# A graph-network, attention and expert block on one core: where TensorE waits for the edge bounds, the one-hots and the projection's statistics

## The chip, the cores and the metric

The kernel runs on one core of a Trainium2 chip. The metric is the device time of one execution in microseconds (us); the median of the runs is compared.

## The reference

1250 rows of 512 float32 are normalised, and three branches start from them. The first is a graph step: for each of 20000 edges, sorted by destination, the source's row is added to the destination's, the sum is divided by the number of edges, multiplied with a 512 x 512 matrix and scaled. The second is a transformer block with eight heads and an attention by exponential features. The third sends each row of the normalised sum, by the value of its first element, through one of eight 512 x 512 matrices.

```
xn = layernorm(x)
agg = segment_sum(xn[src], dst) / max(deg, 1)
gnn = xn + alpha * (agg @ W.T + b)
h = layernorm(xn, g1, be1); q, k, v = split(h @ Wqkv + bqkv)        # 8 heads of 64
q', k' = exp(q @ P - max), exp(k @ P - max)                         # 256 features
kv = sum over n of k' v;  attn = (q' @ kv) / (q' @ sum k')
y = xn + attn @ Wproj + bproj
mix = y + gelu(layernorm(y, g2, be2) @ W1 + b1) @ W2 + b2
x = x + gnn + mix
xl = layernorm(x); bin = number of thresholds below xl[:, 0]
out = x + xl @ FW[bin]
```

## The kernel before, in words

The rows are ten tiles (t) of 125, in three groups of 4, 4 and 2. Large products are split in a high and a low float32r part, and a product is then three matmuls for each of four blocks of the contraction (L1297, `split_product`), twelve in all. All work is written out by hand for five engines. Each engine has its own instruction list and waits for semaphores; TensorE's list sets the order.

The stages on TensorE are: transposes of the edge table and of the normalised rows; ten value products ("v", t); then four pairs of heads p. Each pair has six query and key products ("qk", p, j) and iterations ("it", p, t), t from 0 to 10. An iteration has feature products of tile t ("kf" and "qf"), the attention product of tile t-1 of the pair before (`attend`, 65 columns), the key sum of tile t-1 (L1412) and the transposes of the query features of tile t-1. The last pair's attention follows by itself ("att", t). Then comes the projection: transposes "attT" of tile t, and behind them the product "proj" of tile t-1; then the MLP in three groups ("up", "down"), with transposes "h2T" of the second normalisation ahead of each group; then routing and the expert products.

The graph step is spread over the stages from ("v", 9) to ("att", 1). For each destination tile u there are three pieces j, and `PIECE_AT` says behind which step of the list each stands. A piece visits six edge tiles. POOL gathers their rows in six indirect DMAs (L625) into one half of a ring of twelve; VectorE makes their one-hots (`mask_piece`, L1018); TensorE multiplies (`sum_piece`, L1338 and L1340) and frees the half, for which POOL and the next mask of that half wait (`used_half`). The sums of rows and of degrees lie in the banks AGG (7) and DEG (4); `zero_sum` opens and closes both with a product with zeros (L1347). How many visits the last piece has comes from `bounds`, an edge-range table that VectorE works out at the start (L973 to L994). TensorE waits for `bounds_ready` ahead of the first value product.

`PsumPlan` gives each result its bank ahead of time: `plan.add(key, banks)` takes the next bank in turn out of those named (work is 0 to 3). TensorE waits in `begin` until the bank's former result has been read out.

In an iteration VectorE takes the maxima of "kf" and "qf" (L1113), for which ScalarE's exponentials (L811) wait, then the iteration's mask, the read-out of attention rows (L1075, L1078) and a copy of the query features (L1085). In the projection it takes for each tile the low half of the attention's transpose (L1149), the row sum with the residual (L1169) and in four tiles a weight subtraction (L1175). Behind the last tile of a group it takes the statistics of all its tiles (`statistics`, L889 and L892), and ahead of the last group's the low halves of "h2T" group 0 (`second_rest`, L1158). POOL makes rstd from the statistics, ScalarE the normalised rows. SyncE's loads wait for steps of TensorE: the projection's weights, the rows x and W1 for the last query and key product, W2 and the kept sum for the last "attT".

Of the kernel before, what the change touches and what calls it, by code (L numbers as in the profile page):

```python
# [14 lines left out]
F32 = mybir.dt.float32  # L15
# [42 lines left out]
def build(nc, x, src, dst, alpha, gW, gb, Wqkv, bqkv, Pm, Wp, bp, W1, b1, W2, b2, g1, be1, g2, be2, FW, out):  # L58
    N, D = x.shape
# [83 lines left out]

    def plan_attention(p, t):
        if t % 2:
            plan.add(("att", p, t // 2), (ATT,))

    plan_qk(0, range(6))
    for p in range(PAIRS):
# [18 lines left out]
    for t in range(NT + 1):  # L168
        if t < NT:
            plan.add(("attT", t), work)  # L170
        if t == NT - 1:
            for c in range(C):
                plan.add(("h2T", c, 0), work)
        if t >= 1:
            plan.add(("proj", t - 1), work)
            plan_gnn(("proj", t - 1))
# [127 lines left out]
    bhl = small("bhl", [128, D], F32R)  # L304
    pick = small("pick", [128, 2, T], F32R)
    eps_kv = small("eps_kv", [128, 2 * FC, DH + 1], F32)
    rden = small("rden", [T, 4], F32)
    prmc = small("prmc", [128, 32], F32)
    g1c, be1c, g2c, be2c, bqkc, b1c = (prmc[:, a:b] for a, b in ((0, 4), (4, 8), (8, 12), (12, 16), (16, 24), (24, 32)))
    alc = small("alc", [128, 2], F32)  # L310
# [63 lines left out]
    with ExitStack() as ctx:  # L374
# [327 lines left out]
        def _(sc):  # L702
# [120 lines left out]
            for t in range(NT):  # L823
                bank = filled(sc, ("attT", t))
                if t >= 2:
                    filled(sc, ("proj", t - 2))
                nc.scalar.copy(atth[:, t % 2, :, :], bank[:, 0:C * T].rearrange("p (c t) -> p c t", t=T)
                               ).then_inc(att_high, 1)
                if t:
                    gnn(("proj", t - 1))  # L830
                if 3 <= t < 3 + C:
                    c = t - 3
                    sc.wait_ge(ld["w1"], 16)
                    nc.scalar.copy(w1h[:, c * M:(c + 1) * M], w1s[:, c * M:(c + 1) * M]).then_inc(w1_high, 1)
                if 6 <= t < 9:
                    sc.wait_ge(rstd_ready, 1)
                    for s in ((0,), (1, 2), (3,))[t - 6]:
                        normalise_tile(xn, hn, s)

            def second_rows(g):  # L840
# [37 lines left out]
        def _(ve):  # L878
# [192 lines left out]
            def attention_rows(p, k):  # L1071

                bank = filled(ve, ("att", p, k))
                sums_ = bank[0:T, 0:4 * (DH + 1)].rearrange("p (a e) -> p a e", e=DH + 1)
                link(nc.vector.reciprocal(rden[:, :], sums_[:, :, DH]))  # L1075
                to = attn[p // 2][:, 2 * k:2 * k + 2, p % 2 * 128:p % 2 * 128 + 128].rearrange(
                    "p t (i e) -> p t i e", e=DH)
                read_out(nc.vector.tensor_tensor(  # L1078
                    to, sums_[:, :, 0:DH].rearrange("p (t i) e -> p t i e", i=2),
                    rden[:, :].rearrange("p (t i) -> p t i", i=2).unsqueeze(3).to_broadcast([T, 2, 2, DH]),  # L1080
                    ALU.mult), ("att", p, k))

            def q_features_by_feature(p, t):
# [20 lines left out]
            qk_rest(0, range(6))  # L1104
            for p in range(PAIRS):
                for t in range(NT):
                    for w, name in enumerate(("kf", "qf")):
                        g = 2 * (p * NT + t) + w
                        bank = filled(ve, (name, p, t))
                        if g >= 4:  # L1110
                            q = g - 4
                            evacuated(ve, (("kf", "qf")[q % 2], q // 2 // NT, q // 2 % NT))
                        nc.vector.tensor_reduce(out=nmax[:, g % 4, :],  # L1113
                                                in_=bank[0:T, :].rearrange("p (i f) -> p i f", i=2), op=ALU.max,
                                                axis=AX, negate=True).then_inc(max_ready, 1)
                    masks(("it", p, t))
                    if t >= 1:
                        if p and t % 2 == 0:
                            attention_rows(p - 1, t // 2 - 1)
                        q_features_by_feature(p, t - 1)  # L1120
                    gnn_rows(("it", p, t))
                    if p == PAIRS - 1 and t == 7:
                        ve.wait_ge(wp_high, 1)
                        nc.vector.tensor_tensor(wpl[:, :, :], wps[:, :, :], wph[:, :, :].bitcast(F32),
                                                ALU.subtract).then_inc(wp_split, 1)
                if p < PAIRS - 1:
                    qk_rest(p + 1, range(2))
                masks(("it", p, NT))
                if p:
                    attention_rows(p - 1, NT // 2 - 1)  # L1130
                bank = filled(ve, ("kv", p))
                read_out(nc.vector.tensor_tensor(kv[:, p % 2, :, :],
                                                 bank[:, 0:2 * FC * (DH + 1)].rearrange("p (f e) -> p f e", e=DH + 1),
                                                 eps_kv[:, :, :], ALU.add), ("kv", p))
                q_features_by_feature(p, NT - 1)
                gnn_rows(("it", p, NT))
                if p < PAIRS - 1:
                    qk_rest(p + 1, range(2, 6))
# [24 lines left out]
            for g in range(3):  # L1163
                for t in tiles(g):
                    if t + 1 < NT:
                        attention_rest(t + 1)
                    masks(("proj", t))
                    bank = filled(ve, ("proj", t))
                    read_out(nc.vector.scalar_tensor_tensor(out=xn[:, t, :], in0=xn[:, t, :], scalar=rst[:, 0, t:t + 1],  # L1169
                                                            in1=bank[0:T, :], op0=ALU.mult, op1=ALU.add), ("proj", t))  # L1170
                    gnn_rows(("proj", t))
                    if 4 <= t < 4 + C:
                        c = slice((t - 4) * M, (t - 3) * M)
                        ve.wait_ge(w1_high, t - 3)
                        nc.vector.tensor_tensor(w1l[:, c], w1s[:, c], w1h[:, c].bitcast(F32),  # L1175
                                                ALU.subtract).then_inc(w1_low, 1)
                evacuated(ve, ("proj", tiles(g)[-1]))
                if g == 2:
                    second_rest(0)
                statistics(xn, g)  # L1180

            def sum_rows(t):
                nc.vector.scalar_tensor_tensor(out=acc[:, t, :], in0=xn[:, t, :], scalar=nm2[:, t:t + 1],
# [95 lines left out]
        def _(pe):  # L1279
# [39 lines left out]
                for c in range(C):  # L1319
                    transposes(("hT", c, j), [hn[:, t, c * 128:(c + 1) * 128] for t in tiles(j)], T, 128)  # L1320

            pe.wait_ge(bounds_ready, 1)
            turn = [pe.alloc_register(f"pe_turn{h}") for h in range(HALVES)]
            landed = [pe.alloc_register(f"pe_landed{h}") for h in range(HALVES)]
            for h in range(HALVES):
# [1 line left out]
                pe.reg_mov(landed[h], 0)  # L1327
                pe.sem_inc(used_half[h], 1)

            def sum_piece(u, h):  # L1330

                pe.reg_add(turn[h], turn[h], 1)
                pe.reg_add(landed[h], landed[h], 16)
                pe.wait_ge(oh_ready[h], turn[h])
                for b in range(h * VISITS, (h + 1) * VISITS):
                    pe.wait_ge(got[b], landed[h])
                    for k in range(2):
                        nc.tensor.matmul(P[AGG][0:T, :], oh[:, b, :], ring[0:T, b, k * D:(k + 1) * D], start=False,  # L1338
                                         stop=False, skip_group_check=True)
                    ins = nc.tensor.matmul(P[DEG][0:T, 0:1], oh[:, b, :], one16[:, 0:1], start=False, stop=False,  # L1340
                                           skip_group_check=True)
                ins.then_inc(used_half[h], 1)

            def zero_sum(key, width, first):

                bank = begin(key) if first else P[plan.order[key][1]]
                ins = nc.tensor.matmul(bank[0:T, 0:width], iota[:, 0:T], zero16[:, 0:1].to_broadcast([T, width]),  # L1347
                                       start=first, stop=not first, skip_group_check=True)
                if not first:
                    ins.then_inc(psum_filled, 1)  # L1350

            def gnn(place_):

# [7 lines left out]
                    transposes(("aggT", u), [agg[:, c * 128:(c + 1) * 128] for c in range(C)], T, 128)  # L1361
                for u, j in pieces_at(place_):
                    h = (PIECES * u + j) % HALVES
                    if j == 0:
                        zero_sum(("agg", u), D, True)
                        zero_sum(("deg", u), 1, True)
                    if j < PIECES - 1:
                        sum_piece(u, h)
                    else:
                        count = pe.value_load(bounds[u:u + 1, 1:2], min_val=1, max_val=STEPS)  # L1370
                        with pe.Fori(0, count) as _i:
                            sum_piece(u, h)
                        zero_sum(("agg", u), D, False)
                        zero_sum(("deg", u), 1, False)

            pe.wait_ge(wv_split, 1)
            for j in range(3):
# [87 lines left out]
            for t in range(NT + 1):  # L1465
                if t < NT:
                    if t % 2 == 0:
                        evacuated(pe, ("att", PAIRS - 1, t // 2))
                    transposes(("attT", t), [attn[c // 2][:, t, c % 2 * 128:c % 2 * 128 + 128] for c in range(C)],
                               T, 128)  # L1470
                if t == NT - 1:
                    pe.wait_ge(normed, NT + tiles(0)[-1] + 1)
                    for c in range(C):
                        transposes(("h2T", c, 0), [hn[:, s, c * 128:(c + 1) * 128] for s in tiles(0)], T, 128)
# [103 lines left out]
```

## Time and profile before

| | |
|---|---|
| median of three runs | 676.2 us (676.11 to 677.06) |
| the profiled execution | 673.89 us |
| its span, first to last instruction | 672.1 us |
| mean granted TensorE clock | 0.945 |
| busy: PE, DVE, ACT, POOL | 581.2, 307.2, 204.3, 245.5 us |
| DMA | 96.04 MB, mean 143 GB/s |

PE is TensorE, DVE VectorE, ACT ScalarE, SP SyncE. Busy time counts instructions at work, idle time is what lies between them, and the trace puts each idle time down to the semaphore that ended it. A granted clock of 1 is 2.4 GHz, of 0.5 it is 1.2 GHz. The profiled execution took 2.3 us less than the median of the runs; sums in the text are of its trace.

### The profile page before, as it was taken

The numbers are of one execution on the slowest core, as the hardware profiler recorded it, in microseconds if no ns is written. First come the engines' busy times: TensorE is split into PE (matmuls) and PEld (weight loads), VectorE is DVE, ScalarE is ACT, GpSimd is POOL, SyncE is SP. The second block draws the span as 40 slices with busy tenths as digits, with TensorE's granted clock in tenths as the row PEclk, the third lists the DMA queues.
The fourth block names the chain that finished last, engine by engine and source line by source line (L and its number), as shares of the span: only waits on it lengthen the run. The fifth ranks groups of instructions, "written<-read, shape, count | busy, mean of one in ns | idle before, by whom it ended". The sixth has DMA issues, their size and how long they took to land. (4 is left out here: it accounts for less than half of the span.)

```text
span 672.1 us, 8887 instructions
## 1 busy us (share of the span) xinstructions
PE 581.2 (86%) x3220; PEld 452.5 (67%) x3220; DVE 307.2 (46%) x586; ACT 204.3 (30%) x382; POOL 245.5 (37%) x312
## 2 busy tenths in 40 slices
PE   2439989998899998999979989997999999917994
PEld 1428767776788866887759687776788888703442
DVE  5972445535354344553436362265682634250111
ACT  2950224432433332333223320146340241201110
POOL 3215164646465654465626350011000101024772
PEclk9959999999999998999979999698999999966998
DMA  8476064656465664565689630007200063664651
GB/s 230 175 227 176 18 170 140 167 147 172 132 175 158 177 173 117 144 180 153 167 223 325 209 95 15 1 1 222 58 0 1 0 205 105 236 228 154 194 184 62
DMA packets 35946, 96.04 MB, mean 143 GB/s; under 512 B 5166, under 2 KB 5406, under 8 KB 35778
## 3 DMA queue, kind: packets, MB, share of 16 engines
q0 software_dynamic: 17520, 56.58, 28.7%
q1 hardware_dynamic: 18383, 38.89, 18.9%
q8 instruction: 27, 0.44, 0.3%
q14 instruction: 16, 0.13, 0.1%
HBM read 82.64 MB, written 13.65 MB: 143 GB/s over the span
## 5 line engine op out<-in xcount | busy, mean ns | idle before, releaser
L625 POOL DMA_INDIRECT ring<-x_rows,idx x180 | 177.4, 985 | 69.6 <-issue 45.7
L1338 PE MATMUL bank<-ring,oh 125*125 125x512 f16 x360 | 97.0, 408 | 18.1 <-DVE oh L1018 17.6
L811 ACT ACTIVATE ering<-bank,nmax 125x256 f32<-125x256 f32 x160 | 62.6, 476 | 103.0 <-DVE nmax L1113 61.1
L1113 DVE TENSOR_REDUCE nmax<-bank 125x2 f32<-125x512 f32 x80 | 51.3, 684 | 56.7 <-PE bank L1289 56.6
L659 POOL TENSOR_SCALAR tmp<-mv 125x4 f32<-125x4 f32 (+1 forms) x6 | 1.5, 249 | 180.4 <-DVE mv L892 180.4
L1338 PEld LDWEIGHTS bank<-ring,oh 125*125 125x125 f16 x360 | 36.6, 142 | 36.4 <-DVE oh L1018 21.5
L1289 PE MATMUL bank<-fw,yT 128*128 x104 | 48.8, 616 | 0.8 <-issue 0.7
L620 POOL COPY idx<-icol 128x6 int32 x30 | 5.6, 188 | 118.7 <-PE bank L1340 96.7
L1289 PE MATMUL bank<-kv,eqT 128*125 128x65 f32 x320 | 42.4, 281 | 2.2 <-DVE attn L1078 2.2
L1289 PEld LDWEIGHTS bank<-kv,eqT 128*125 128x125 f32 x320 | 41.0, 201 | 3.3 <-DVE attn L1078 2.7
L1412 PE MATMUL bank<-v,ering 125*128 125x65 f32 x320 | 41.9, 274 | 0.7 <-ACT ering L811 0.7
L1412 PEld LDWEIGHTS bank<-v,ering 125*128 125x128 f32 x320 | 39.0, 192 | 1.1 <-issue 1.0
L1098 DVE SCALAR_TENSOR_TENSOR qT<-bank,prmc,qT 64x500 fp32r<-64x500 f32 (+1 forms) x24 | 15.6, 650 | 47.9 <-ACT qT L788 47.7
L1289 PE MATMUL bank<-gwT,aggT 128*125 128x512 f32 x80 | 36.4, 598 | 0.4 <-ACT aggT L720 0.4
L1085 DVE COPY eqT<-bank 128x500 f32<-128x500 f32 x40 | 27.0, 676 | 19.9 <-PE bank L1305 19.9
L1340 PEld LDWEIGHTS bank<-one,oh 125*125 125x125 f16 x180 | 25.4, 141 | 15.4 <-issue 1.9
L860 ACT ACTIVATE gf<-bank,prmc 128x500 f32<-128x500 f32 (+1 forms) x24 | 14.4, 609 | 70.4 <-PE bank L1297 70.4
L1297 PE MATMUL bank<-hTh,wqkh 128*128 128x500 f32 (+1 forms) x96 | 35.6, 371 | 0.0
L1297 PE MATMUL bank<-h2h,w1h 128*128 128x500 f32 (+1 forms) x96 | 33.9, 353 | 1.6 <-DVE h2l L1158 1.6
L1289 PEld LDWEIGHTS bank<-fw,yT 128*128 128x128 f32 x104 | 19.6, 198 | 21.7 <-issue 21.7
L1297 PE MATMUL bank<-hTl,wqkh 128*128 128x500 f32 (+1 forms) x96 | 33.9, 353 | 0.0
L1297 PE MATMUL bank<-hTh,wqkl 128*128 128x500 f32 (+1 forms) x96 | 33.8, 352 | 0.0
(223 smaller groups left out, 1224.0 us busy)
## 6 DMA issues: line engine op xcount, KB each, us to landing
fw<-in_L_ffn_W SPq DMA_DIRECT2D x3, 1024.0 KB, 7.8
fw<-in_L_ffn_W SPq DMA_DIRECT2D x1, 3072.0 KB, 13.7
ring<-x_rows,idx POOLq DMA_INDIRECT x180, 3.7
gst<-in_x SPq DMA_DIRECT2D x10, 224.0 KB
acc_kept<-gst SPq DMA_DIRECT2D x10, 224.0 KB
acc<-acc_kept SPq DMA_DIRECT2D x1, 2240.0 KB
wqk<-in_L_mix_Wqkv SPq DMA_DIRECT2D x1, 2048.0 KB, 10.0
w1s<-in_L_mix_W SPq DMA_DIRECT2D x1, 2048.0 KB, 25.3
```

Source lines behind the costliest of these rows:

```text
L620: nc.gpsimd.tensor_copy(idx[:, h * VISITS:(h + 1) * VISITS], icol[:, bass.ds(tile_, VISITS)]).then_inc(idx_set, 1)
L625: gp.indirect_dma_start(out=ring[:, b, :].bitcast(F32), out_offset=None, in_=d_x16, in_offset=bass.IndirectOffsetOnAxis(ap=idx[:, b:b + 1] ...
L811: e = nc.scalar.activation(ering[:, 2 * (t % 2) + w, i * NF:(i + 1) * NF], bank[0:T, i * NF:(i + 1) * NF], ACT.Exp, bias=nmax[:, g % 4, i: ...
L860: read_out(nc.scalar.activation(gf[:, m, 0:cn], bank[:, 0:cn], ACT.Gelu, bias=b1c[:, m:m + 1]), ("up", n, m))
L1085: read_out(nc.vector.tensor_copy(eqT[:, :, t * T:(t + 1) * T], bank[:, 0:2 * FC * T].rearrange("p (f t) -> p f t", t=T)), ("qT", p, t))
L1098: ins = nc.vector.scalar_tensor_tensor(out=qkT[w][o, i, c0:c0 + cn], in0=bank[r, 0:cn], scalar=bqkc[r, w * C + p:w * C + p + 1], in1=qkT[w ...
L1113: nc.vector.tensor_reduce(out=nmax[:, g % 4, :], in_=bank[0:T, :].rearrange("p (i f) -> p i f", i=2), op=ALU.max, axis=AX, negate=True).th ...
L1289: ins = nc.tensor.matmul(out_, a, b, start=(n == 0), stop=(n == len(pairs) - 1))
L1297: ins = nc.tensor.matmul(out_, a, b, start=(start and i + j == 0), stop=(stop and 3 * i + j == n - 1))
L1338: nc.tensor.matmul(P[AGG][0:T, :], oh[:, b, :], ring[0:T, b, k * D:(k + 1) * D], start=False, stop=False, skip_group_check=True)
L1340: ins = nc.tensor.matmul(P[DEG][0:T, 0:1], oh[:, b, :], one16[:, 0:1], start=False, stop=False, skip_group_check=True)
L1412: ins = nc.tensor.matmul(P[bank_][:, a * (DH + 1):(a + 1) * (DH + 1)], ering[:, 2 * (t % 2), a * 128:(a + 1) * 128], v65[:, t, 2 * p + i, ...
```

## The change

TensorE's wait for the bounds moves to its first piece. The mask of an iteration moves ahead of the maxima. The first product of a sum opens it (`start`), and the closing zero product has one column in both banks. The last pair's attention takes its banks out of the four of `work`; the reciprocals have two places. In the projection "h2T" of group 0 moves one tile ahead and takes the banks 4 to 7, the second normalisation's four rows come two in each of two tiles, the statistics instruction stands behind each tile's row sum, and the low halves of "h2T" behind tile 8. What is left of `statistics` at the end of a group is the aggregation.

```
     def plan_attention(p, t):
         if t % 2:
-            plan.add(("att", p, t // 2), (ATT,))
+            plan.add(("att", p, t // 2), (ATT,) if p < PAIRS - 1 else work)
...
-        if t == NT - 1:
+        if t == NT - 2:
             for c in range(C):
-                plan.add(("h2T", c, 0), work)
+                plan.add(("h2T", c, 0), (4, 5, 6, 7))
...
-                if 6 <= t < 9:
+                if 6 <= t < 8:
                     sc.wait_ge(rstd_ready, 1)
-                    for s in ((0,), (1, 2), (3,))[t - 6]:
+                    for s in ((0, 1), (2, 3))[t - 6]:
                         normalise_tile(xn, hn, s)
...
-                link(nc.vector.reciprocal(rden[:, :], sums_[:, :, DH]))
+                link(nc.vector.reciprocal(rden[:, k % 2, :], sums_[:, :, DH]))
...
                 for t in range(NT):
+                    masks(("it", p, t))
                     for w, name in enumerate(("kf", "qf")):
...
-                    masks(("it", p, t))
                     if t >= 1:
...
                                                             in1=bank[0:T, :], op0=ALU.mult, op1=ALU.add), ("proj", t))
+                    evacuated(ve, ("proj", t))
+                    link(nc.vector.bn_stats(st[:, t, :], xn[:, t, :]))
                     gnn_rows(("proj", t))
...
-                evacuated(ve, ("proj", tiles(g)[-1]))
-                if g == 2:
-                    second_rest(0)
-                statistics(xn, g)
+                    if t == NT - 2:
+                        second_rest(0)
+                for t in tiles(g):
+                    ins = nc.vector.bn_aggr(mv[:, t, :], st[:, t, :])
+                ins.then_inc(stats, 1)
...
-            pe.wait_ge(bounds_ready, 1)
...
-            def sum_piece(u, h):
+            def sum_piece(u, h, first=False):
...
+                    opens = first and b == h * VISITS
                     for k in range(2):
-                        nc.tensor.matmul(P[AGG][0:T, :], oh[:, b, :], ring[0:T, b, k * D:(k + 1) * D], start=False,
-                                         stop=False, skip_group_check=True)
-                    ins = nc.tensor.matmul(P[DEG][0:T, 0:1], oh[:, b, :], one16[:, 0:1], start=False, stop=False,
+                        nc.tensor.matmul(P[AGG][0:T, :], oh[:, b, :], ring[0:T, b, k * D:(k + 1) * D],
+                                         start=opens and k == 0, stop=False, skip_group_check=True)
+                    ins = nc.tensor.matmul(P[DEG][0:T, 0:1], oh[:, b, :], one16[:, 0:1], start=opens, stop=False,
...
-            def zero_sum(key, width, first):
-
-                bank = begin(key) if first else P[plan.order[key][1]]
-                ins = nc.tensor.matmul(bank[0:T, 0:width], iota[:, 0:T], zero16[:, 0:1].to_broadcast([T, width]),
-                                       start=first, stop=not first, skip_group_check=True)
-                if not first:
-                    ins.then_inc(psum_filled, 1)
+            def end_sum(key):
+
+                nc.tensor.matmul(P[plan.order[key][1]][0:T, 0:1], iota[:, 0:T], zero16[:, 0:1], start=False, stop=True,
+                                 skip_group_check=True).then_inc(psum_filled, 1)
...
+                    if u == 0 and j == 0:
+                        pe.wait_ge(bounds_ready, 1)
                     if j == 0:
-                        zero_sum(("agg", u), D, True)
-                        zero_sum(("deg", u), 1, True)
+                        begin(("agg", u))
+                        begin(("deg", u))
                     if j < PIECES - 1:
-                        sum_piece(u, h)
+                        sum_piece(u, h, j == 0)
...
-                        zero_sum(("agg", u), D, False)
-                        zero_sum(("deg", u), 1, False)
+                        end_sum(("agg", u))
+                        end_sum(("deg", u))
```

## Rows read from the trace of the kernel before

**Rows 1.** The page, part 1: busy us (share of the span), instructions of each engine
```profile
PE 581.2 (86%) x3220; PEld 452.5 (67%) x3220; DVE 307.2 (46%) x586; ACT 204.3 (30%) x382; POOL 245.5 (37%) x312
```
**Rows 2.** Waits of PE: line waited for: us in total, times, longest
```profile
PE bank L1338 <- DVE oh L1018: 17.6, 13, 3.2
...
PE bank L1305 <- DVE attl L1149: 3.6, 1, 3.6
PE bank L1289 <- DVE attn L1078: 2.2, 3, 0.7
PE bank L1297 <- DVE h2l L1158: 1.6, 1, 1.6
```
**Rows 3.** Timeline, value products: start, us, engine, line, operation [idle before <-releaser]
```profile
27.58 2.44 DVE L948 TENSOR_TENSOR hTl<-hTf,hTh 128x500 fp32r<-128x500 f32 x4
...
44.93 0.76 PE L1297 MATMUL bank<-wvh,hTh 128*125 128x512 f32 x1 [16.47 <-DVE bounds L994]
...
47.38 0.12 DVE L1057 MEMSET v<- 125x80 f32 x1 [1.36 <-DMA residual_rows<-bhl]
...
49.74 0.69 DVE L1061 TENSOR_TENSOR v<-bank,bvb 125x512 f32<-125x512 f32 x1 [2.23 <-PE bank L1297]
...
58.09 0.69 DVE L1061 TENSOR_TENSOR v<-bank,bvb 125x512 f32<-125x512 f32 x1 [2.09 <-PE bank L1297]
```
**Rows 4.** Timeline, first products of the six pieces that waited for one-hots inside iterations
```profile
121.10 0.65 PE L1338 MATMUL bank<-ring,oh 125*125 125x512 f16 x2 [0.58 <-DVE oh L1018]
...
129.51 0.65 PE L1338 MATMUL bank<-ring,oh 125*125 125x512 f16 x2 [0.73 <-DVE oh L1018]
...
144.22 0.65 PE L1338 MATMUL bank<-ring,oh 125*125 125x512 f16 x2 [0.44 <-DVE oh L1018]
...
178.34 0.65 PE L1338 MATMUL bank<-ring,oh 125*125 125x512 f16 x2 [1.72 <-DVE oh L1018]
...
346.40 1.11 PE L1338 MATMUL bank<-ring,oh 125*125 125x512 f16 x2 [3.17 <-DVE oh L1018]
...
394.53 0.65 PE L1338 MATMUL bank<-ring,oh 125*125 125x512 f16 x2 [1.97 <-DVE oh L1018]
```
**Rows 5.** Timeline of VectorE ahead of the last of these
```profile
390.11 2.28 DVE L1124 TENSOR_TENSOR wpl<-wps,wph 128x2048 fp32r<-128x2048 f32 x1
...
392.31 1.28 DVE L1113 TENSOR_REDUCE nmax<-bank 125x2 f32<-125x512 f32 x2
```
**Rows 6.** DMA queues 350 to 360, then 360 to 372; the last gather, its landing time
```profile
q1 hardware_dynamic: 1079, 2.18, 106.5%
...
q0 software_dynamic: 824, 2.73, 57.5%
q1 hardware_dynamic: 621, 2.09, 44.4%
...
359.74 0.95 POOL L625 DMA_INDIRECT ring<-x_rows,idx  x1 [0.30 <-issue]
...
DMA to landing us min/median/max: 11.3/11.3/11.3
```
**Rows 7.** Chain that ended last: start, us, what; closing, opening, and one visit
```profile
371.70 0.28 PE bank L1347 x2
...
383.12 0.22 PE bank L1347 x2
383.34 0.49 PE bank L1338 x2
```
**Rows 8.** Timeline, the last pair's attention; chain, the first projection
```profile
414.36 1.96 PE L1289 MATMUL bank<-kv,eqT 128*125 128x65 f32 x16 [0.73 <-DVE attn L1078]
...
421.13 3.62 PE L1289 MATMUL bank<-kv,eqT 128*125 128x65 f32 x16 [0.74 <-DVE attn L1078]
...
427.75 4.35 PE bank L1297 x12
```
**Rows 9.** Groups by line: busy us, mean ns | idle us before <-releaser
```profile
L1169 DVE SCALAR_TENSOR_TENSOR x<-x,rst,bank 125x512 f32<-125x512 f32 x10 | 7.5, 746 | 19.9 <-PE bank L1297 19.9
```

More of the change, by code:

```diff
@@ L306, in build @@
     eps_kv = small("eps_kv", [128, 2 * FC, DH + 1], F32)
-    rden = small("rden", [T, 4], F32)
+    rden = small("rden", [T, 2, 4], F32)
     prmc = small("prmc", [128, 32], F32)
@@ L1079, in attention_rows @@
                     to, sums_[:, :, 0:DH].rearrange("p (t i) e -> p t i e", i=2),
-                    rden[:, :].rearrange("p (t i) -> p t i", i=2).unsqueeze(3).to_broadcast([T, 2, 2, DH]),
+                    rden[:, k % 2, :].rearrange("p (t i) -> p t i", i=2).unsqueeze(3).to_broadcast([T, 2, 2, DH]),
                     ALU.mult), ("att", p, k))
@@ L1470, in _ @@
                                T, 128)
-                if t == NT - 1:
+                if t == NT - 2:
                     pe.wait_ge(normed, NT + tiles(0)[-1] + 1)
```

## The prediction

> **What bounds the kernel now.** I read four views in this order: busy time, the waits of TensorE, the order in time around each wait, and the DMA's share of the one crowded stretch. The first says that TensorE computes for 86% of the span while nothing else is past half [rows 1]. What can be won is therefore TensorE's idle time, its redundant matmuls, and the stretches in which it runs at 1.2 GHz instead of 2.4. The second gives names to the idle time that this change is near: 17.6 us for one-hots, 3.6 us and 1.6 us in the projection, 2.2 us in the last pair's attention [rows 2]; with the 16.5 us behind the edge bounds [rows 3] they are 41.5 us. The reader should see that no DMA and no POOL instruction is among them: POOL's 180 gathers run behind TensorE, and become a matter only where something else fills the DMA engines [rows 6].
>
> **Part 1, the bounds.** TensorE's first value product starts at 44.93 after 16.47 us idle, released by the bounds. What it really needs is there at 30.0: the low halves of the first four row tiles (27.58 + 2.44) [rows 3]. So the wait can go, but not all of its time is won. The value products write four banks (0 to 3) in turn, and VectorE empties the first of them only after its own list of bounds, biases and a fill of ones at 47.38. Before this fill it waits for DMAs that depend on the bias rows and not on TensorE. So VectorE's first evacuation moves to about 47.5, is 0.69 long, and the fifth product may start at about 48.25. Four products fit ahead of it: one takes 2.78 us in the steady state ((58.09 - 49.74)/3), the first after the idle time took 4.81 (44.93 to 49.74) [rows 3], and two of them still wait for ScalarE to empty their banks, which I put at 38. Before, the fifth started at about 58.05. The gain is 58.05 - 48.25 = 9.8 us, less 2.0 us (4.81 - 2.78) if TensorE comes out of the new idle time at half clock again. It will have stood idle for three to five microseconds ahead of the fifth product, so I take the loss: **7.8 us**, ends 5.8 (slow for twice as long) and 9.8. The gathers for the first two pieces still start when the bounds are known, and TensorE reaches its first piece nearly 9 us after the first six have landed.
>
> **Part 2, one-hots at the head of an iteration.** VectorE's order in an iteration is now two maxima (1.28 us), then the mask (0.94). With the mask first it is ready 1.28 us earlier, as long as VectorE was not idle for its own sake. It gains at most the whole wait or 1.28 us, whichever is less. The waits inside iterations are 0.58, 0.73, 0.44, 1.72, 3.17 and 1.97 [rows 4]. The last follows a 2.28 us subtraction on VectorE (390.11) that the maxima queue behind (392.31) [rows 5]; the mask will queue behind it as well, and gains its 1.28. Gain: 0.58 + 0.73 + 0.44 + 1.28 + 1.28 = **4.3 us**, ends 3 and 5, without the 3.17, which part 2b takes. What waits of the 17.6 us is left lies at the query and key products, where the diff moves nothing. The price is that the maxima, and the exponentials behind them, come up to 0.94 us later in 19 iterations. They are covered: behind each mask TensorE has a piece of six visits at 0.49 us [rows 7], 2.9 us, before the next iteration wants these exponentials. A mask now also waits for its half of the ring ahead of the maxima; that half was freed by the piece before the last.
>
> **Part 2b, the one wait that is not won.** At 346.40 TensorE comes out of the 3.17 us at half clock: the first visit shows 1.11 where the others show 0.65 [rows 4], and the whole piece takes twice its six visits of 0.49 [rows 7], some 2.9 us more. The mask moved ahead would give 1.3 + 2.9 = 4.2 us at this place. But here the DMA engines are full. The last product of the queries and keys has released 5 MB of rows and weights from SyncE's queue. Between 350 and 360 all traffic is of that queue, at 106% of what the engines have, though the six gathers of this piece had been issued, the last of them at 359.74 and the first some 6 us earlier; from 360 to 372 both queues move [rows 6]. The last one takes 11.3 us to land, at 371.0, where 3.7 us is the page's median for all; the pair that closes the sum stands right behind its visit, at 371.70 [rows 7]. So TensorE already takes the last visits of this piece as they land. So I hold the end of that piece where it is, relative to the loads: **0 us**, ends -1.5 (its waits cost clock) and +4.2 (earlier gathers get in earlier).
>
> The Trainium skill speaks against that reading ("DMA: Bandwidth & Descriptors", section "Queues, rings and completion order"): an engine goes round between the queues that have work, packet by packet. By that rule gathers issued 4 us earlier would share from then on, and the sum would be 4.2 us better. The row of 350 to 360 disagrees with the rule, that of 360 to 372 agrees.
>
> **Part 3, sums opened by their first product.** A pair of zeroing matmuls costs 0.22 to 0.28 us where it stands in the chain; two products and the one-column count take 0.49 [rows 7]. Ten opening pairs go; three of them stand in front of a one-hot wait that stays or of the DMA wait, so seven count: 7 x 0.24 = 1.7. Ten closing pairs lose their 512 columns and keep two one-column matmuls, about 0.06 each: 10 x (0.27 - 0.12) = 1.5. Together **3.2 us**, ends 1.5 and 4.7 (all twenty pairs at 0.24). No cover hides it: TensorE's own time is the path.
>
> **Part 4, the last pair's attention on four banks.** Three waits of 0.73 for VectorE's read-out go: 2.2 us [rows 2]. The doubled reciprocal tile costs nothing. TensorE's clock falls in this stretch: sixteen attention products take 1.96 us at 414.36 and 3.62 at 421.13, and the first projection takes 4.35 [rows 8] against 2.78, the time of twelve such matmuls in the value products [rows 3]. The loss is (3.62 - 1.96) + (4.35 - 2.78) = 3.2, and about as much again over the pair of tiles at 417 (1.4) and the transposes and bias product (0.8): 5.4 us. It came after two of these waits, but also after many 65-column products, and I can't tell which of the two took the clock down. Ends 0 and 5.4; I take 3.5, nearer the upper, since such products alternate with other work all through the pairs without a fall. Part 4: **5.7 us**.
>
> **Part 5, the projection.** Now four tiles' statistics come together and hold back the next low half; the fourth group of transposes of the second normalisation needs the bank behind it: 3.6 us. After the last tile the first MLP product waits 1.6 us for its low halves [rows 2]. The transposes now have banks of their own (4 to 7), stand one tile earlier, and their low halves are made between the last two tiles. **5.2 us**, ends 3 and 7. The cost is one statistics instruction of 0.68 us in each tile's turn on VectorE instead of four at once. It is hidden: in the ten tiles VectorE waited 19.9 us for projections [rows 9], and takes 6.8. The tightest are those with a weight subtraction too, with about 0.3 us left. The w2 and acc loads are released by the last attention transpose, now a few us closer to their use; they have ScalarE's rows and activations ahead of it as cover. Everything behind the first MLP product moves as it is.
>
> **Sum.** 7.8 + 4.3 + 0 + 3.2 + 5.7 + 5.2 = 26.2 us. Against the profiled execution's own 673.89 (span 672.1 and 1.8 around it) that is 647.7. The median of the runs is 2.3 above the profiled one, so the forecast is 676.2 - 26.2 = **650.0 us**.
>
> **The rivals.**
> (a) Everything opens: the gathers get through and the clock stays up in the attention: 650.0 - 4.2 - 1.9 = 643.9. For it: both queues move after 360. Against it: the ten microseconds before.
> (b) The freed time at the start does not arrive, because TensorE waits as long at the banks: 650.0 + 7.8 = 657.8. For it: the first evacuation does not move. Against it: four products then lie behind instead of ahead.
> (c) Slower: a mask at the head blocks VectorE until its half of the ring is free, and maxima and exponentials stand behind it, so TensorE waits for the exponentials. If the whole 2.95 us of a piece were passed on in each of the 19 iterations it would be 56 us, and the time 706. It decides from 26.2/19 = 1.4 us each. Against it: a half is free as soon as the last but one piece is summed, an iteration or more earlier; and the delay it leaves otherwise, 0.94 us, would not suffice even uncovered.
> (d) The tile by tile statistics hold up the projection as much as the groups did, and the clock stays down: 650.0 + 5.2 + 3.5 = 658.7.
>
> **How the numbers follow.** Forecast 0.62; (a) 0.16; (b) 0.08; (d) 0.09; (c) 0.03; and 0.02 that the parts cancel to nothing. The unknown costs span 643 to 657; with (a) and (b) taken in the range is 642.5 to 658. Faster by over 0.2% (1.4 us, what a measurement of this kernel can tell) 0.95, same 0.02, slower 0.03.
>
> **What would show it.** TensorE's first value product at about 30 and its fifth near 48, with a wait for VectorE's evacuation between them; no one-hot waits inside iterations but two of about 1.8 and 0.7 us; a wait for the gathers of three to four microseconds in the third piece of the last pair; no waits for the attention's read-out and at most a short stretch at half clock there; four groups of transposes without a gap in the projection. The prediction is wrong if value products start at 44 still, if exponentials show up among TensorE's waits, or if the time from the first MLP product to the end is not what it was.

## The result and the profile after

The changed kernel takes 641.38 us, the median of four runs (640.75 to 644.2), against 676.36 for the kernel before (676.11 to 677.06). The ratio is 0.949 (0.946 to 0.952): 35.0 us less, where 26.2 were forecast. The direction was right, the size was not, and the time lies 1.1 us below the range. The profiled execution took 640.75 us, span 638.9, so in the traces the difference is 33.2 us (672.1 to 638.9). The other 1.8 us lie between executions: the profiled one of before was 2.5 us faster than this median (2.3 us faster than the 676.2 that the forecast went by), that of the changed kernel 0.6 us [rows 1 to 9 are of the profiled one].

TensorE is busy for 568.7 us of the shorter span, and nothing else came near it (page of the changed kernel, busy us and share):

```profile
PE 568.7 (89%) x3200; PEld 443.6 (69%) x3200; DVE 307.9 (48%) x586; ACT 204.8 (32%) x382; POOL 247.0 (39%) x312
```

TensorE's waits in the changed kernel (line waited for: us in total, times, longest), to be set beside [rows 2]:

```profile
PE bank L1341 <- DVE oh L1018: 12.3, 9, 2.6
...
PE bank L1300 <- DVE v L1061: 4.0, 1, 4.0
PE bank L1480 <- DVE attl L1149: 2.5, 3, 1.4
PE bank L1300 <- DVE hTl L948: 1.6, 1, 1.6
PE bank L1341 <- DMA ring<-x_rows,idx: 1.4, 2, 0.8
```

The waits for the bounds, for the attention's read-out (DVE attn) and for the MLP's low halves (DVE h2l) are gone. One-hots fell from 17.6 to 12.3 us. New are 4.0 us for VectorE's evacuation of the value products, 1.6 us for the low halves ahead of them, and a 1.4 us wait in the projection. The wait for gathers is not new. It grew from 0.6 to 1.4 us; the kernel before has one such wait, in the third piece of the last pair's iterations:

```profile
371.05 0.65 PE L1338 MATMUL bank<-ring,oh 125*125 125x512 f16 x2 [0.58 <-DMA ring<-x_rows,idx]
```

The places in order of time, from the timeline of the changed kernel:

```profile
29.77 0.76 PE L1300 MATMUL bank<-wvh,hTh 128*125 128x512 f32 x1 [1.61 <-DVE hTl L948]
...
47.84 0.76 PE L1300 MATMUL bank<-wvh,hTh 128*125 128x512 f32 x1 [4.00 <-DVE v L1061]
...
165.96 0.65 PE L1341 MATMUL bank<-ring,oh 125*125 125x512 f16 x2 [0.74 <-DVE oh L1018]
...
330.57 0.65 PE L1341 MATMUL bank<-ring,oh 125*125 125x512 f16 x2 [2.08 <-DVE oh L1018]
...
351.70 0.65 PE L1341 MATMUL bank<-ring,oh 125*125 125x512 f16 x2 [0.68 <-DMA ring<-x_rows,idx]
353.12 0.64 PE L1341 MATMUL bank<-ring,oh 125*125 125x512 f16 x2 [0.76 <-DMA ring<-x_rows,idx]
...
374.91 0.65 PE L1341 MATMUL bank<-ring,oh 125*125 125x512 f16 x2 [0.72 <-DVE oh L1018]
```

The rows that wait for oh answer [rows 4]: inside iterations three one-hot waits are left. The 3.17 at half clock became 2.08 at full clock, with 0.65 for the first visit, in this execution (the section on the clock below).

How far the changed kernel leads at the same piece of work, worked out from starts in the two timelines:

| place | before | after | lead | step |
|---|---|---|---|---|
| first query and key product | 79.51 | 71.72 | 7.8 | 7.8 |
| piece at ("qk", 3, 2) | 328.77 | 314.42 | 14.35 | 6.6 |
| piece at ("it", 3, 6) | 383.20 | 364.85 | 18.35 | 4.0 |
| piece at ("it", 3, 10) | 402.84 | 383.21 | 19.6 | 1.3 |
| first projection's bias product | 426.96 | 400.89 | 26.1 | 6.4 |
| first MLP product | 471.96 | 438.52 | 33.4 | 7.4 |
| end of the span | 672.1 | 638.9 | 33.2 | -0.2 |

### The profile page after: what moved, and what is told of

It reads as the page before. It is cut to its first block and busy times, and to the rows that moved or that the text cites. A ratio compares the mean times of both kernels' runs of the same rounds, so it can differ in the third digit from the quotient of the medians.

```text
span 638.9 us, 8861 instructions
## 1 busy us (share of the span) xinstructions
PE 568.7 (89%) x3200; PEld 443.6 (69%) x3200; DVE 307.9 (48%) x586; ACT 204.8 (32%) x382; POOL 247.0 (39%) x312
## 5 line engine op out<-in xcount | busy, mean ns | idle before, releaser
L625 POOL DMA_INDIRECT ring<-x_rows,idx x180 | 179.3, 996 | 69.6 <-issue 45.7
L1341 PE MATMUL bank<-ring,oh 125*125 125x512 f16 x360 | 93.8, 398 | 13.8 <-DVE oh L1018 12.3
L1292 PE MATMUL bank<-kv,eqT 128*125 128x65 f32 x320 | 38.7, 268 | 0.0
L1292 PEld LDWEIGHTS bank<-kv,eqT 128*125 128x125 f32 x320 | 37.8, 188 | 0.6 <-issue 0.5
L1278 DVE TENSOR_TENSOR res<-bank,res 128x512 f32<-128x512 f32 x13 | 9.0, 692 | 53.3 <-PE bank L1292 53.3
```

Source lines behind the costliest of these rows:

```text
L625: gp.indirect_dma_start(out=ring[:, b, :].bitcast(F32), out_offset=None, in_=d_x16, in_offset=bass.IndirectOffsetOnAxis(ap=idx[:, b:b + 1] ...
L1292: ins = nc.tensor.matmul(out_, a, b, start=(n == 0), stop=(n == len(pairs) - 1))
```

## The experiments

Four kernels undo one part of the change each, one undoes the projection's part, and two do one part alone on the kernel before. Two ask about the gathers, one repeats the changed kernel, and two try for more. All are timed in rounds beside the kernel before, whose medians in the three jobs were 677.05, 675.59 and 676.48.

**The bounds back (u_bounds).**

```
+            pe.wait_ge(bounds_ready, 1)
             turn = [pe.alloc_register(f"pe_turn{h}") for h in range(HALVES)]
...
-                    if u == 0 and j == 0:
-                        pe.wait_ge(bounds_ready, 1)
```

> The changed kernel with TensorE's wait for the edge bounds back ahead of the first value product. The changed kernel takes 641.4 us. The sum's own term is 7.8 us: fifth value product back from about 48 to 58, first product slow after 15 us idle. So 649.2. Rival, the restart at 48 costs nothing there: 651.2. If nothing else in the kernel was waiting for the later gathers, no other wait changes.

Measured: 648.69 us (646.82 to 652.64), 7.3 slower. The part is what the sum said, within the scatter.

**The mask behind the maxima again (u_mask).**

```
                 for t in range(NT):
-                    masks(("it", p, t))
                     for w, name in enumerate(("kf", "qf")):
...
+                    masks(("it", p, t))
                     if t >= 1:
```

> The changed kernel with the mask back behind the maxima. Theory A (the prediction's): 4.3 us slower, 645.7, since the third piece of the last pair ends with its gathers anyway. Theory B (the two traces): the wait at the first piece of the last pair goes back from 2.1 to 3.2, the clock falls to a half for some 7 us there (3 us), and the wait for the gathers (1.4 us in the changed kernel) shrinks by 0.9: 4.3 + 1.1 + 3.0 - 0.9 = 7.5 slower, 648.9.

Measured: 650.22 us (647.91 to 652.84), 8.8 slower. The forecast's 4.3 falls. TensorE's waits in this kernel:

```profile
PE bank L1341 <- DVE oh L1018: 18.3, 13, 3.4
...
PE bank L1341 <- DMA ring<-x_rows,idx: 0.8, 1, 0.8
```

Waits for one-hots are 6.0 us more, waits for gathers 0.6 less. The spans differ by 9.9 (648.8 to 638.9). TensorE's named waits thus account for 5.4 of the 9.9; the other 4.5 are slow matmuls and other shifts behind the waits: in this execution the clock was down from about 244 to 252 and from 384 to 388, and not where I had named it. There, from the piece at ("qk", 3, 2) to that at ("it", 3, 6), this kernel took 51.0 us, the changed kernel 50.4 and the kernel before 54.4. The medians show the price of a later mask, but this trace does not show it paid at the place that theory B named.

**Sums opened and closed by zeros again (u_sums).**

```
-                        begin(("agg", u))
-                        begin(("deg", u))
+                        zero_sum(("agg", u), D, True)
+                        zero_sum(("deg", u), 1, True)
...
-                        end_sum(("agg", u))
-                        end_sum(("deg", u))
+                        zero_sum(("agg", u), D, False)
+                        zero_sum(("deg", u), 1, False)
```

> The changed kernel with both sums opened and closed by products with zeros as before. The prediction's term: 3.2 us, 644.6. Rival: between the value products and the last pair the traces show some 1.2 us more gain than the terms of masks and sums together; if that is the sums', it is 4.4 us, 645.8, near the upper end of 4.7.

Measured: 644.14 us (643.32 to 644.66), 2.8 slower, nearer the forecast's 3.2 than the rival's 4.4. The ratios' intervals of the two kernels overlap, so the medians alone don't decide. The traces do: beside the changed kernel this one falls back by 0.4 us at a tile's opening and closing, 3.0 us in all by the last piece, and in two tiles, where a one-hot wait covers it, by less than 0.2.

**One bank for the last pair's attention again (u_att).**

```
-            plan.add(("att", p, t // 2), (ATT,) if p < PAIRS - 1 else work)
+            plan.add(("att", p, t // 2), (ATT,))
```

> The changed kernel with the last pair's attention on one bank again. Theory A (the read-out waits took the clock down): three waits of 0.73 come back and with them half clock for over 10 us, 2.2 + 5.4 = 7.6 us, 649.0. Theory B (it was the narrow products, and the changed kernel kept the clock for another reason): 2.2 us alone, 643.6, granted clock 1.0 over the attention.

Measured: 647.99 us (646.57 to 651.1), 6.6 slower. Stretches of this kernel around its attention (busy us of each engine, then the granted clock, DMA share, GB/s):

```profile
384.00:392.00 8.00, 8.00 (x68) 6.96 (x67) 3.57 (x9) 1.83 (x5) 0.39 (x3) 1.00 0.02 6
392.00:409.00 17.00, 14.80 (x81) 12.40 (x80) 3.18 (x9) 0.58 (x1) 0.00 (x0) 0.79 0.05 16
```

The same attention in the kernel before, in the changed kernel, and in the kernel before with four banks alone (the next but one experiment), one fence each:

```profile
407.00:425.00 18.00, 15.79 (x89) 13.40 (x88) 3.36 (x10) 0.57 (x1) 0.00 (x0) 0.79 0.05 15
```
```profile
395.00:401.00 6.00, 5.05 (x47) 4.82 (x47) 2.66 (x8) 1.05 (x2) 0.00 (x0) 1.00 0.01 3
```
```profile
400.00:426.00 26.00, 25.05 (x179) 21.02 (x179) 9.96 (x24) 4.06 (x9) 0.00 (x0) 1.00 0.04 11
```

With the waits the mean clock is 0.79, without them 1.00, and the products are the same. The waits took the clock down, not the narrow products alone. (The profiled execution of u_att is the slowest of its five, and also waits 2.8 us for gathers, where the changed kernel waits 1.4.)

**The projection as before (u_proj).** The edits of the diff in `plan`, ScalarE's normalisation, VectorE's statistics and TensorE's "h2T" are taken back.

```
-                    evacuated(ve, ("proj", t))
-                    link(nc.vector.bn_stats(st[:, t, :], xn[:, t, :]))
...
+                evacuated(ve, ("proj", tiles(g)[-1]))
+                if g == 2:
+                    second_rest(0)
+                statistics(xn, g)
...
-                if t == NT - 2:
+                if t == NT - 1:
                     pe.wait_ge(normed, NT + tiles(0)[-1] + 1)
```

> The changed kernel with the projection's statistics in groups, the second normalisation's transposes one tile later on banks 0 to 3 and their low halves behind the last tile. The prediction's term: 5.2 us, 646.6. The two traces, from the first projection's bias product to the first MLP product, less the half clock at its start: 5.5, plus up to 1.7 if the half clock after the long wait comes back as well.

Measured: 647.53 us (646.63 to 648.96), 6.2 slower, between the term and the term with its half clock.

**The mask alone (o_mask) and the four banks alone (o_att), each on the kernel before.** The edits are those of the diff.

> The kernel before with one edit: the mask of an iteration ahead of the maxima. Theory A (only the waits count, and the third piece of the last pair ends with its gathers): 4.3 us faster, 672. Theory B (the same edit taken out of the changed kernel cost 8.8 us, of which 6 us were waits and the rest half clock behind them): 6 to 9 us faster, 668 to 670, and the last pair's third piece ends over 2 us earlier against the loads.

Measured: 667.06 us (665.3 to 669.01) beside 676.48, 9.4 faster (ratio 0.987, 0.984 to 0.989), just above theory B. At the place I had held at nothing, this kernel shows:

```profile
341.52 0.65 PE L1338 MATMUL bank<-ring,oh 125*125 125x512 f16 x2 [1.85 <-DVE oh L1018]
...
361.60 0.59 PE L1338 MATMUL bank<-ring,oh 125*125 125x512 f16 x2
```

No gather is among its waits, and from the piece at ("qk", 3, 2) to that at ("it", 3, 6) its lead over the kernel before grows from 3.6 to 7.1 us. So 3.5 of the 7.1 us between the two spans (672.1 and 665.0) come from the place priced at 0: 1.3 of the wait, 1.3 of half clock (it fell here too, behind the first visits, but for a shorter time) and 0.9 at the piece that no longer waits for a gather. The four iterations (0, 4), (0, 6), (0, 9) and (1, 0) give 0.8, 1.0, 0.6 and 1.2 us, against 0.58, 0.73, 0.44 and 1.28 in the sum, and (3, 8) gives 1.24.

> The kernel before with one edit: the last pair's attention takes its banks from four, with two places for the reciprocals. Taken out of the changed kernel it cost 6.6 us. If the three waits are what brings the clock down in that stage, and not the width of the products, the clock stays at 1.0 there, attention and first projection take 7.6 us less: 668.6. If the clock falls all the same: 2.2 us, 674.

Measured: 668.27 us (665.52 to 669.85), 8.2 faster (ratio 0.988, 0.986 to 0.990), with the clock at 1.00 (above).

**What holds the gathers: W1 first (w1_first), x rows later (x_later).**

```
+            sp.dma_start(w1s[:, :].rearrange("p (c n) -> p c n", n=M),
+                         W1.rearrange("(c p) n -> p c n", p=128)).then_inc(ld["w1"], 16)
             for g, (t0_, tn) in enumerate(GROUPS):
                 by_rows(xn[:, t0_:t0_ + tn, :], tile_rows(x, t0_, tn), ld["xn"])
-            sp.dma_start(w1s[:, :]...
```

> The changed kernel with W1's load ahead of the loads of x rows on SyncE's queue. Asks what holds the gathers of the third piece of the last pair for some 8 us. Theory A (transfers of x rows hold them, W1's don't): the gathers move while W1 moves and land within 4 to 7 us of issue, the piece waits for none of them, 1.4 us faster, 640.0; the fifth piece's gathers are held instead. Theory B (any backlog of SyncE's queue holds them until it is nearly gone): same landing times and same time.

Measured: 641.82 us (639.52 to 645.51), no change that this scatter could show, though no gather is among TensorE's waits. DMA queues of this kernel, 334 to 338, while the first of the six gathers (issued from 335.4 to 341.7) waited (packets, MB, time of the packets as a share of 16 engines' span):

```profile
q1 hardware_dynamic: 395, 1.59, 101.4%
```

POOL's queue moved nothing here either, and what did move was SyncE's loads. The six gathers' times to land, in this kernel and in the changed one:

```profile
DMA to landing us min/median/max: 8.3/9.2/9.4
```
```profile
DMA to landing us min/median/max: 9.6/9.9/12.0
```

Theory A expected 4 to 7 and falls. Theory B's "same landing times" doesn't hold to the end either: the last gather landed 2.6 us sooner, and the stretch from the piece at ("qk", 3, 2) to that at ("it", 3, 6) took 48.7 us for 50.4. So the order of the loads does matter a little to these gathers; in the median it is lost in the scatter.

```
+            filled(sp, ("qf", PAIRS - 1, 5))
             for g, (t0_, tn) in enumerate(GROUPS):
                 by_rows(xn[:, t0_:t0_ + tn, :], tile_rows(x, t0_, tn), ld["xn"])
```

> The changed kernel with the loads of x rows and of W1 asked for only when the sixth iteration's query features of the last pair are filled (some 20 us later). The third piece's gathers then land in 3.7 us and its waits for them (0.68 and 0.76) go: 640.0. The later pieces take the crowding: if their gathers are held 8 us too, pieces 27 to 29 have 9 us or more to spare by the trace and wait for nothing. Rival: a later piece waits as long, same time.

Measured: 657.18 us (656.45 to 659.33), 15.8 slower. For the gathers the first half of the expectation came: without SyncE's loads beside them the third piece's six landed in 3.5 us (window 334 to 341.9), and TensorE waited for none:

```profile
ring<-x_rows,idx POOLq DMA_INDIRECT x6, 3.5
```

This is the experiment that shows SyncE's loads to be what holds them. But the expectation had left out who else is on SyncE's list. The residual rows of tile 9 are loaded behind these loads, and ScalarE, which scales them inside an iteration, stood still for them; TensorE waited for its exponentials. ScalarE's waits in this kernel, 340 to 400:

```profile
ACT gst L726 <- DMA gst<-in_x: 23.9, 1, 23.9
```

TensorE's waits in it:

```profile
PE bank L1293 <- ACT ering L812: 16.0, 2, 15.5
```

**The changed kernel once more (after_again).**

> The changed kernel once more beside the others, to see how far its time and that of the kernel before scatter from job to job: 641.4 within 1.5 us; a ratio of 0.949 within 0.003.

Measured: 640.79 us (638.47 to 641.25), ratio 0.947 (0.945 to 0.949).

**More of the same: masks of the query and key products one product earlier (qk_ahead), and that with W1 first (qk_w1).**

```
+            masks(("qk", 0, 0))
             qk_rest(0, range(6))
...
-                    masks(("qk", p, j))
+                    if j + 1 < len(qk_groups):
+                        masks(("qk", p, j + 1))
                     ve.wait_ge(q_high, p * len(qk_groups) + j + 1)
...
                 if p < PAIRS - 1:
+                    masks(("qk", p + 1, 0))
                     qk_rest(p + 1, range(2))
```

> The changed kernel with each mask that stands at a query and key product made one product earlier on VectorE. The six waits there are 1.28, 1.24, 1.22, 1.24, 2.56 and 1.22 us = 8.8, and 1.7 us at half clock follow the longest. If these waits are VectorE's order alone, all go: 10.5 us faster, 630.9, unless the halves of the ring are not free yet. Rival: the gathers or the release of the ring become the bound, half of it, 636.

Measured: 629.76 us (627.9 to 631.82), ratio 0.932 (0.928 to 0.936), 11.6 us below the changed kernel. Of the 12.3 us of one-hot waits three waits, 3.5 us, are left, and none for gathers:

```profile
PE bank L1344 <- DVE oh L1018: 3.5, 3, 2.1
```

> Masks at the query and key products one product earlier, which by itself took 629.8, together with W1's load ahead of the x rows. The third piece of the last pair then waits for no gather: in the kernel without the second edit that wait was gone already (no gather among TensorE's waits), so no further gain is expected from the sum of waits: 629.8 within 1.5 us. Rival: the gathers were still what ended that piece, 1 us faster.

Measured: 629.11 us (627.39 to 630.11), the same within the scatter. This version and the one above are faster than both kernels.

## Why the prediction was wrong in size

By its own steps, the forecast beside what taking the part out of the changed kernel, or doing it alone on the one before, measured (us):

| part | forecast | measured |
|---|---|---|
| 1, bounds | 7.8 | 7.3 (out) |
| 2 and 2b, mask | 4.3 + 0 | 8.8 (out), 9.4 (alone) |
| 3, sums | 3.2 | 2.8 (out) |
| 4, attention | 5.7 | 6.6 (out), 8.2 (alone) |
| 5, projection | 5.2 | 6.2 (out) |
| all | 26.2 | 35.0; the five taken out add up to 31.7 |

The kernels with a part taken out ran in other jobs than the changed kernel. Measured by how far each still leads the kernel before of its own job, the five are 6.6, 8.2, 2.1, 5.9 and 6.9, together 29.7. Each number of the last column is therefore good to about 1 us.

**Part 1 held.** The first value product started at 29.77 (forecast 30.0), the fifth at 47.84 (48.25), behind a new wait of 4.00 for VectorE, at half clock. The step is 7.8 us. The gathers of the first pieces were there in time.

**Part 2 held for the waits it named**, within 0.3 us each, and the price of later maxima was indeed covered: TensorE's waits for exponentials are what they were (0.7 and 0.4 us).

**Part 2b is the step that failed.** The forecast put this term at 0, because it held the end of the third piece fixed relative to SyncE's loads. That this end hangs on the gathers was right: the piece's last visit waited 0.58 us for one in the kernel before (the row at 371.05 above, which the prediction overlooked when it found no DMA among the waits), and 0.76 us in the changed kernel. But the gathers don't land at a fixed time behind the loads. Landing time of the last one in the changed kernel:

```profile
DMA to landing us min/median/max: 12.0/12.0/12.0
```

It was issued at 341.08, that is 13.5 us after the first load (327.59), where the kernel before issued it 17.6 us after (359.74 and 342.11) and waited 11.3 [rows 6]. Issued 4.1 us earlier, it landed 3.4 us earlier (25.5 against 28.9 us after the first load). In the trace of o_mask it landed 25.3 us after. In the other eight traces with this order of loads it landed 25.1 to 27.6 us after, in none as late as in the kernel before. The earlier issue is not all of it: in the five traces that issue it at the same 13.5 us it landed anywhere between 25.1 and 27.3.

What the wrong hold cost: the mask part measured 8.8 and 9.4 us in the medians where 4.3 were forecast. In the profiled pair the place gives 4.0 us (0.2 of them the opened sum's): 1.1 of the wait and 3.0 of half clock, less 0.5 at the gathers; o_mask alone gives 3.5. That this comes so near the +4.2 given as the term's upper end is in part luck of these executions. The second profile of the changed kernel waited 2.3 us for gathers and took half clock behind them, so its lead over the kernel before grows by only 2.2 us there; and the kernel with the mask put back loses only 0.6 us there to the changed kernel, since its clock stayed up. So that the end moves is shown, and that the mask is worth 4 to 5 us more than its five named waits; how much of this is regularly won at this place, and how much as half clock elsewhere, stays open.

I read "nothing moves before 360" as a time that belongs to the loads. The times from issue to landing of the next pieces (11.3 us, then less) were at hand, and 13.5 + 11.3 = 24.8 would have been the nearer estimate.

The rule I had set against it (the Trainium skill, "DMA: Bandwidth & Descriptors", section "Queues, rings and completion order": an engine takes packets from the queues that have work in turn) gave the better sum. But the traces don't show that sharing in the first microseconds after the issue: in the changed kernel, from 334 to 340, with gathers issued from 334.8 on, the only traffic is again SyncE's queue's:

```profile
q1 hardware_dynamic: 732, 1.42, 106.9%
```

No view shows when the work of a gather enters its queue, so this doesn't tell whether the rule fails or the queue was still empty.

**Part 3 held.** In the timelines a tile gives 0.4 us, and less than 0.2 where a wait covers it: 3.0 us up to the last piece.

**Part 4 was sized too low by discounting the clock.** 2.2 us of waits and 5.4 us of half clock were counted, and 3.5 of the 5.4 taken. In both directions the clock follows the waits; the whole 7.6 came, and the measured values lie around it (6.6 and 8.2).

**Part 5 came to 6.2** for 5.2: the half clock behind the 3.6 us wait had been left out (the first projection products behind it, from 463.64 on, show 0.63 us where later ones show 0.39). The statistics were hidden but for one new wait of 1.37 us for a low half, which on VectorE stands behind a tile's statistics (0.69) and weight subtraction (1.22); the prediction had given these tiles a margin of 0.3.

**What stays open.** The parts taken out one by one make 31.7 us (29.7 beside each job's own kernel before) and the whole is 35.0, and medians of one kernel differ by up to 1.5 us between jobs. Some of the rest may be half clock that more than one part prevents; no run separates that. The conversion from the trace to the medians added a part: 33.2 us in the spans, 35.0 in the medians, and the forecast had applied a trace's sum to a median that lay 2.3 us higher than its trace.

**Of the signs named ahead**: value products at 30 and 48 with a wait between, no read-out waits, the clock at 1.0 in the attention, four gapless groups of transposes, and an unchanged time from the first MLP product to the end (200.1 and 200.4 us) came. Three one-hot waits are left in iterations (0.74, 2.08, 0.72), where I had named two of about 1.8 and 0.7; the sum itself left the third. The wait for gathers was 1.4 us, not three to four. Rivals (b), (c) and (d) fell; (a), "everything opens", was nearest, at 643.9; its gathers landed earlier and its clock stayed up in the attention, though the gathers still came a little late.

## What to carry to other kernels

Where one engine computes for nine tenths of the span, each wait of it that is another engine's order, and not another engine's work, can be taken for the price of moving an instruction. Ask of each: what did the waiting engine's supplier do just before, and did that have to come first; this paid three times here (mask before maxima, mask before the query's read-out, statistics by tile). And price such a wait with the slow matmuls that often follow it. Price a crowded queue by the time from issue to landing, with a margin: that time ran from 10.1 to 13.8 us for the last gather of the same piece in the eleven traces with the same order of loads.

## What the runs showed of the hardware that I had not expected

**The clock falls at a wait in one execution and not in the next.** The same kernel, profiled twice, has the same 2.56 us wait at the piece behind ("qk", 2, 4). In the first the next visit takes 1.01, in the second 0.65, and the first loses 1.6 us by the next piece:

```profile
240.37 1.01 PE L1341 MATMUL bank<-ring,oh 125*125 125x512 f16 x2 [2.56 <-DVE oh L1018]
```
```profile
240.22 0.65 PE L1341 MATMUL bank<-ring,oh 125*125 125x512 f16 x2 [2.56 <-DVE oh L1018]
```

At the first piece of the last pair's iterations the kernel before waited 3.17 us and came out slow (1.11) [rows 4]. The kernel with the mask put back waited longer and came out fast; the one with earlier query masks waited 2.08 us, as the changed kernel did, and came out slow where the changed kernel did not:

```profile
338.49 0.65 PE L1341 MATMUL bank<-ring,oh 125*125 125x512 f16 x2 [3.38 <-DVE oh L1018]
```
```profile
319.64 1.11 PE L1344 MATMUL bank<-ring,oh 125*125 125x512 f16 x2 [2.08 <-DVE oh L1018]
```

The 2.56 us wait is in twelve of the fourteen traces: nine came out of it slow, three fast. So the half clock behind one wait of two to three microseconds is not a fixed term, and one profiled execution shows one draw. In the attention, where three waits follow one another, the traces agree: the clock fell in all three that had the waits (the kernel before, u_att and o_mask, with 0.79 us for the first projection's bias product) and in none of the eleven without (0.49 to 0.50 us).

**Gathers behind a backlog of another queue** moved nothing for some 4 us (W1 first) to 7 us (the other five traces looked at) while that queue kept the engines at about 100 to 107%, and landed 8.3 to 12.8 us after their issue; without the backlog (x_later) they landed in 3.5 us. What ends the silence was not found.
